# Two transformer layers with routed experts: gate rows in pairs, pad tails at their slots, a split scatter later, the experts' norm in batch two

### What does this kernel compute?

```python
# in each layer
mod = (_silu(c) @ wmod).reshape(8, 6, 1, -1)
sa, ca, ga, sb, cb, gb = ...
h = _layernorm(x) * (1 + ca) + sa
x = x + ga * attention(h)             # softmax(q k^T) v, 512 x 512 for each batch
h = _layernorm(x) * (1 + cb) + sb
x = x + gb * experts(h)
# layer 0's router: scores = cosine(token, expert) + 0.1 * bonus, without the expert of
# least plain product, top 2 of 8, softmax of two;
# expert e: gelu(h @ W1[e] + b1[e]) @ W2[e] + b2[e]
# layer 1's router: argmax(h @ Wr + br)
# every token gets its expert's relu(h @ W1[e] + b1[e]) @ W2[e] + b2[e], and from each
# other expert i the row relu(b1[i]) @ W2[i] + b2[i]
```

### What was edited?

- The eight loads of layer 1's gate rows, which the queue issued in a row ahead of the copies `keep`, are issued two behind each of the first four copies.
- Layer 1's pad tails are issued after the fetch of tile 7, once the slots of the last set are there, and not after tile 15's. The position of the tails is computed with the slots.
- Layer 1's last scatter, eight indirect DMAs, had its first half ahead of all `rows_out` and its second half behind `rows_out(1)`; now the halves stand behind `rows_out(3)` and `rows_out(7)`.
- Layer 0's norms of the experts' rows, and the two transposes that need them, go from the setup into batches 0 and 1. The transposes go to `ps_b`. `rest_out(0)` stands ahead of `ln1(0, 1)`.
- The row maximum 2 stands ahead of the modulation rows.

```diff
@@ queue on SyncE
-            sp.wait_ge(route_done, 3)
+            sp.wait_ge(slot_ready, 3)
             pad_tails(0, slice(0, 4))
...
-            for b in range(NB):
-                load_gate_rows(b)
             for q in range(NB - 1):
                 keep(1, q)
+                for b in range(NB)[2 * q:2 * q + 2]:
+                    load_gate_rows(b)
             routed(1, 0)
             sp.wait_ge(up_mm[0], BIAS + ALL[0])
             fetch1(0)
             keep(1, NB - 1)
             fetch1(1)
+            sp.wait_ge(slot_ready, 6)
+            pad_tails(1, slice(0, 8))
             routed(1, 1)
             fetch1(2)
             fetch1(3)
-            sp.wait_ge(route_done, 6)
-            pad_tails(1, slice(0, 8))
             routed(1, LAST)
@@ TensorE
                 if L == 0:
-                    tr(ps_p[:, 1, 3 * D:4 * D], wsm[0][:, 3, :], ident[:, :])
-                    pe.wait_ge(s_dve, 4)
-                    k = 2 * D + E * HC
-                    tr(ps_p[:, 1, k:k + E], erow[:, 0, :], ident[0:E, 0:E])
-                    last = tr(ps_p[:, 1, k + E:k + 2 * E], erow[:, 1, :], ident[0:E, 0:E])
+                    last = tr(ps_p[:, 1, 3 * D:4 * D], wsm[0][:, 3, :], ident[:, :])
                 last.then_inc(s_pe, 1)
+
+            def setup_experts():
+
+                pe.wait_ge(s_dve, 5)
+                pe.wait_ge(y_add, BIAS + 1)
+                tr(ps_b[:, 0:E], erow[:, 0, :], ident[0:E, 0:E])
+                tr(ps_b[:, E:2 * E], erow[:, 1, :], ident[0:E, 0:E]).then_inc(experts_tr, 1)
...
+                    if L == 0 and (b, j) == (1, 2):
+                        setup_experts()
@@ GpSimd
-                else:
-                    scatter(1, 2, 0, 2)
...
             for t in range(ALL[1]):
                 rows_out(t)
-                if t == 1:
-                    scatter(1, LAST, 1, 2)
+                if t in (3, 7):
+                    scatter(1, LAST, t // 4, 2)
@@ VectorE
+            def experts_out():
+
+                dve.wait_ge(experts_tr, 1)
+                v.tensor_copy(RW[0][:, :], ps_b[:, 0:2 * E]).then_inc(experts_ready, 1)
...
+                    if L == 0 and (b, j) == (0, 2):
+                        expert_norms()
...
+                    if L == 0 and (b, j) == (1, 3):
+                        experts_out()
...
             mod_columns(0)
+            rest_out(0)
             ln1(0, 1)
-            expert_norms()
-            rest_out(0)
             for L in (0, 1):
                 NQ = ALL[L] // 4
                 row_max(L, 0)
                 row_max(L, 1)
+                row_max(L, 2)
                 if L == 0:
                     mod_rows(0, 0)
                     mod_rows(0, 1)
                     ln1(0, 2)
-                row_max(L, 2)
                 for b in range(NB):
                     body(L, b)
```

More of the change, by code:

```diff
@@ L230, in adaln_kernel @@
         b2_out, b2_in = sem("b2_out"), sem("b2_in")
+        experts_tr, experts_ready = sem("experts_tr"), sem("experts_ready")
         r_prod = sem("r_prod")
@@ L567, in head_g @@
                     pe.wait_ge(y_add, BIAS + b - 2)
+                    if b == 3:
+                        pe.wait_ge(experts_ready, 1)
                 mm(ps_b[:, :], A[L][:, :], hT[:, b % 2, :], start=True, stop=True).then_inc(g_mm[L], 1)
@@ L600, in prob_v @@
                 pe.wait_ge(o_done[L], BIAS + n - 1)
+                if L == 0 and n == 1:
+                    pe.wait_ge(rows_ready, 1)
                 for c in range(J):
@@ L738, in _ @@
                 if L == 0:
-                    pe.wait_ge(s_dve, 5)
+                    pe.wait_ge(s_dve, 4)
                 for b in range(NB):
@@ L927, in _ @@
                         pool.wait_ge(mod_in[0], 32)
-                        pool.wait_ge(s_dve, 5)
+                        pool.wait_ge(s_dve, 4)
                         for k in range(3):
@@ L1232, in rest_out @@
                     v.tensor_copy(woT[:, :], ps_p[:, 1, 3 * D:4 * D])
-                    v.tensor_copy(RW[0][:, :], ps_p[:, 1, k:k + 2 * E])
                 else:
@@ L1439, in route @@
                     link(v.tensor_tensor(base[:, :], num[L][:, g, :], cap[:, 0:E], ALU.add))
+                    if g == LAST:
+                        link(v.tensor_tensor(tail[L][:, :], num[L][:, g + 1, :], cap[:, 0:E], ALU.add))
                     tv = tot[:, 0:N].rearrange("p (e c) -> p e c", e=E)
@@ L1448, in route @@
                     k, w = SEG[L][g], TILES[L][g]
-                    if g == LAST:
-                        link(v.tensor_tensor(tail[L][:, :], num[L][:, g + 1, :], cap[:, 0:E], ALU.add))
                     if k == 2 * E:
```

### What did one profiled run look like?

How to read it: one execution, slowest core, us unless ns; L and a number is a source line. 1 busy time by engine, 2 the same in 40 slices (tenths; PEclk the granted TensorE clock), 3 DMA queues, 4 the chain that set the end, 5 groups by cost and what they waited for, 6 DMA issues and landing times.

```text
span 586.8 us, 13039 instructions
## 1 busy us (share of the span) xinstructions
PE 475.1 (81%) x3333; PEld 404.1 (69%) x3334; DVE 359.7 (61%) x1423; ACT 318.8 (54%) x983; POOL 250.8 (43%) x289
## 2 busy tenths in 40 slices
PE   3869998786788869999999867999996256949992
PEld 1457776665688768899869645677776246849992
DVE  6666888798555761344136735999978846314441
ACT  1347776453566745666647544777665023627661
POOL 4132111047570176130545683674214657515442
PEclk9979999787889999999999897999999668979998
DMA  6099200012367569578847245121002497877870
GB/s 189 3 279 315 78 19 20 18 46 72 100 210 193 159 179 276 168 227 247 265 144 230 64 139 112 46 58 43 19 20 85 167 306 250 272 205 226 241 235 11
DMA packets 78256, 87.07 MB, mean 148 GB/s; under 512 B 9084, under 2 KB 57175, under 8 KB 78196
## 3 DMA queue, kind: packets, MB, share of 16 engines
q1 hardware_dynamic: 70772, 69.55, 40.4%
q0 software_dynamic: 7424, 16.81, 8.7%
HBM read 60.57 MB, written 22.08 MB: 141 GB/s over the span
## 4 chain that ended last, share of the span: by engine, by line
PE 17%; DMA 12%; DVE 11%; POOL 10%; issue 9%; SPq 2%; ACT 0%; POOLq 0%; ACTq 0%; DVEq 0%
PE ps_s L695 6%; PE ps_o L702 6%; POOL xs_scratch L879 5%; POOL yg L890 5%; DMA xt<-xs_scratch 3%; DMA yg<-ys_scratch,yslot 3%; DMA out_dram<-probT,xt 2%; DVE acc L1356 2%; DVE stats L1257 1%; DVE negm L1324 1%; PE ps_a L687 1%; DMA xs_scratch<-R,slot 1%; PE ps_s L586 1%; PE ps_o L602 1%; DMA xs_scratch<-pad 1%
## 5 line engine op out<-in xcount | busy, mean ns | idle before, releaser
L1082 ACT ACTIVATE V<-ps_s,b1T 128x128 f32<-128x128 f32 x448 | 128.2, 370 | 67.9 <-PE ps_s L695 67.9
L879 POOL DMA_INDIRECT xs_scratch<-R,slot x96 | 94.9, 988 | 105.4 <-DVE slot L1445 73.5
L702 PE MATMUL ps_o<-W,V 128*128 x896 | 121.6, 279 | 9.6 <-ACT V L1082 7.0
L695 PE MATMUL ps_s<-xT,W 128*128 128x128 f32 x896 | 124.0, 283 | 0.0
L702 PEld LDWEIGHTS ps_o<-W,V 128*128 128x128 f32 x896 | 111.1, 195 | 11.7 <-issue 11.6
L695 PEld LDWEIGHTS ps_s<-xT,W 128*128 128x128 f32 x896 | 113.6, 199 | 0.6
L602 PEld LDWEIGHTS ps_o<-V,probT 128*128 128x128 f32 x512 | 68.8, 197 | 30.2 <-issue 26.1
L890 POOL DMA_INDIRECT yg<-ys_scratch,yslot x64 | 63.2, 987 | 59.5 <-DMA ys_scratch<-yt 27.6
L1564 DVE TENSOR_TENSOR yt<-ps_o,B 128x128 f32<-128x128 f32 x72 | 20.6, 290 | 88.8 <-PE ps_o L702 64.3
L586 PE MATMUL ps_s<-hT,gT 128*128 128x512 f32 x128 | 69.5, 632 | 5.6 <-ACT gT L969 5.6
L602 PE MATMUL ps_o<-V,probT 128*128 128x128 f32 x512 | 69.4, 280 | 1.9 <-ACT probT L969 1.9
(11 more groups left out here) (230 smaller groups left out, 685.4 us busy)
## 6 DMA issues: line engine op xcount, KB each, us to landing
W<-in_L_ffn_W_dram SPq DMA_DIRECT2D x112, 256.0 KB
xt<-xs_scratch SPq DMA_DIRECT2D x40, 192.5 KB, 3.6
prob<-xs_scratch SPq DMA_DIRECT2D x72, 64.0 KB
ys_scratch<-yt SPq DMA_DIRECT2D x36, 128.0 KB
R<-Hc SPq DMA_DIRECT2D x16, 256.0 KB, 3.4
R<-in_L_attn_q_dram SPq DMA_DIRECT2D x8, 256.0 KB, 4.0
R<-mod_scratch SPq DMA_DIRECT2D x8, 256.0 KB, 12.2
xs_scratch<-pad SPq DMA_DIRECT2D x1, 1540.0 KB, 10.4
```

Of the source, the lines that this page charges most:

```text
L695: last = mm(ps_s[:, r % 2, c * P:(c + 1) * P], W1[:, r, c * P:(c + 1) * P], xT[:, r % 2, :], start=True, stop=True)
L702: last = mm(ps_o[:, r % 2, 0:D], hTm[:, r % 2, c, :], W2[L][:, bass.ds(e, 1), c, :].rearrange("p a d -> p (a d)"), start=(c == 0), stop=(c ...
L879: g.indirect_dma_start(out=xs_d[L], out_offset=bass.IndirectOffsetOnAxis(ap=slot[L][:, COL[L][s] + c:COL[L][s] + c + 1], axis=0), in_=R[:, ...
L1082: last = fn(hTm[:, r % 2, c, :], ps_s[:, r % 2, c * P:(c + 1) * P], ACT.Gelu if L == 0 else ACT.Relu, bias=b1T[L][:, bass.ds(e * HC + c, 1)])
```

### What were the times without the change?

| | before |
|---|---|
| time, median of 3 | 587.42 us |
| the profiled execution's own time | 588.5 us |
| its span | 586.8 us |
| PE (TensorE) busy | 475.1 us, 81% |
| DVE (VectorE) busy | 359.7 us, 61% |
| ACT (ScalarE) busy | 318.8 us, 54% |
| POOL (GpSimd) busy | 250.8 us, 43% |
| mean granted TensorE clock | 0.934 of full speed |
| moved by DMA | 87.07 MB |

### What did the forecast say?

The prediction took all three changed places to hold time on the path that sets the end: 10 (between the layers) + 7 (pad tails) + 2 (later scatter) + 3 (start) = 22 us, so 587.4 becomes 565 us, range 558 to 575.

### Faster or slower?

New time over old: 0.9892, so faster.

The changed kernel takes 580.92 us (median of 8 runs, 578.85 to 583.29), the kernel before 587.32 us (8 runs, 585.07 to 589.61). The ratio is 0.9892 with a 95% interval of 0.9864 to 0.9919: about 6.4 us faster, where 22 were predicted.

A forecast was written before the change was run, and what follows sets the result against it.

The forecast's parts named there:

- the 10 us: Between the layers: spreading the gate-row loads in pairs leaves the last gather alone; difference 11.3 us, counted as 10.
- slack of about a batch: Layer 1's first four batches: beside later gathers, a pair of gate-row loads was said to have about a batch to spare.
- its ways to the other side: Gate pairs slow four batches by 4 us each, scatters hold row stores back two times 5 us; near 591 us; slower 0.02.
- The pad tails: Layer 1's experts: sent after tile 7's fetch, tails lie in time the queue waits for stores; 7 of 10.6 us gained.
- The later scatter: Layer 1's experts: tile 10's fetch waited for a row store behind four scatters; with these later it gains perhaps 2 us.
- The start: Setup: ScalarE's row-maximum wait and TensorE's norm wait both go, the norm's VectorE work moves to batch zero; 3 us net.
- The wait for a row maximum behind the modulation rows: At the start: ScalarE's wait of 5.00 us was to go.
- TensorE's wait of 1.10 us for the norms: At the start: TensorE's wait of 1.10 us for the experts' norm was to go.

### Why was the prediction wrong?

The direction was right and the size was not: 22 us were predicted, 6.4 measured, and 580.92 us lies outside the range of 558 to 575. Of its four terms one failed outright, one was too large, one was not to be seen, and one was about right.

**The main cause: the gate-row loads moved from one gather onto two others, and the 10 us that this gave between the layers were lost in the attention behind it.** The prediction said that beside later gathers a pair of loads has slack of about a batch. That step failed. Where nothing holds a body back, GpSimd issues the last gather that the next combination of rows needs 0.4 us behind the copy `keep`, and that copy is what releases a pair: gather at 360.87 us and pair at 361.17, gather at 393.58 and pair at 393.85. ScalarE had worked the rows before it and wanted the first of the two gathers at 365.7, 4.9 us after its issue. Those two gathers took 9.91 and 9.35 us to land, where the median of all was 2.6. ScalarE waited for the rows (5.09 us in the first case), so TensorE idled 4.54 and 3.98 us, and the two bodies lasted 18.9 us instead of 13.8. The second and the fourth pair cost nothing. By the time of the second the first wait had held the copy back while GpSimd went on: a gather issued 0.3 us ahead of that pair took 9.9 us too, but brought rows that were wanted more than 17 us later. At the fourth no gather was in flight. The lead of the changed kernel over that before was 15.7 us at the first copy and 5.4 at the last.

Two runs show it. With the eight loads put back in a row, the kernel was as fast as with the pairs within the noise (0.9895 of the kernel before, 0.9848 to 0.9941, against 0.9892), with one long wait instead of two. With four of the loads behind the fourth copy and four behind the fifth, when the last gather is over, it took 568.64 us, 0.9716 of before, and no gather of layer 1's attention took longer than 4.4 us. The 10 us that the prediction counted are there, 1.8% or 10.3 us by ratios, but only where the loads meet no gather that is needed soon. The Trainium skill's page "DMA: Bandwidth & Descriptors" says in "Issuing engines are not separate DMA queues" that DMAs started by ScalarE, SyncE or GpSimd run on the same 16 DMA engines and interleave; the trace agrees, as SyncE's loads held up gathers that GpSimd had issued just before them. How the engines divide their time between the two was not measured.

The prediction had this among its ways to the other side, at 4 us for each of four pairs. The size was near (5.1), the count was two. The trace of before held the answer. These are its first copy and the last gather of the rows that ScalarE began to combine at 380.40 us; the next two copies, at 390.10 and 404.05, have such a gather 0.4 us behind them too:

```profile
376.15 0.63 SPq L442 DMA_DIRECT2D R<-Hc  x1
376.53 0.95 POOL L890 DMA_INDIRECT yg<-ys_scratch,yslot  x1 [0.30 <-issue]
```

**The pad tails.** The prediction said that ahead of tile 8's fetch they lie in time in which the queue waits for stores, and counted 7 of 10.6 us. The queue did wait there before, 7.4 us from its issue at 485.23 to tile 8's at 492.64, but for the store of tile 0's rows, which stood behind half of the last scatter. The changed kernel moved that half too, and that store went out 9.8 us after tile 0's transposes (at 467.09) instead of 15.8 (at 472.69). First the kernel before, then the changed one:

```profile
488.45 1.04 POOL L901 DMA_INDIRECT out_dram<-probT,xt  x1 [0.30 <-issue]
```

```profile
476.93 0.99 POOL L911 DMA_INDIRECT out_dram<-probT,xt  x1 [3.55 <-DVE probT L1588]
```

With the pad tails alone put back the queue had only 2.8 us between its issues for tiles 7 and 8, so tails of 5.2 us no longer fitted. In the changed kernel they ran from 480.45 to 485.69 us, tile 8's rows were asked for at 487.10, and took 5.80 us to land. TensorE idled 7.05 us ahead of tile 8. With the pad tails alone put back, tile 8 came 7.3 us sooner after tile 0 (18.6 against 25.9), tile 16 9.4 us later after tile 8 (30.2 against 20.8), and the kernel rose from 0.9892 to 0.9975. The net worth is 2.2 us by the tiles and 4.9 by the ratio of times; why the two differ is open. The term was too large by about 2 us by the ratio, whose noise nearly reaches 7, and by more by the tiles.

**The later scatter** was counted as 2 us of gain at tile 10. It is none that can be seen: with the old scatter the tiles 0 to 16 took 46.6 us as with the new one, and the time was 0.9872 of before. In the changed kernel the late second half holds tile 16 back: its last scatter, issued at 506.28 us, landed 4.11 us later, only then was tile 16 fetched, and TensorE idled 2.84 us. With the old scatter tile 16 waited for nothing, but tile 8 waited 9.48 us instead of 7.05. That the one offsets the other is a reading of two traces, as the same order gave such differences too. Pad tails and scatter together are worth 5.7 us by the ratio with both put back (0.9989), where 9 were predicted.

**The start** was counted as 3 us. The setup alone made the kernel 0.9967 of before, 1.9 us by that ratio and 3.0 by the medians, with an interval that still includes no gain. The steps in it were only half right. The wait for a row maximum behind the modulation rows did not go; it moved one row block on and shrank from 5.00 to 4.09 us, since VectorE must still work those rows and a layer norm somewhere. What went is TensorE's wait of 1.10 us for the norms, ahead of its first values.

By ratios, the setup gives 0.3%, pad tails and scatter 1.0%, and the pairs beside the loads in a row take 0.2% back, which is within the noise. These three steps lead from the kernel before to the changed one, so they must add up to its 1.1%.

### What carries over to other kernels?

A load that is moved off the critical path still needs the same DMA time; look at the trace for what is in flight and needed at once at the new place, not only at whether its own reader can wait. Slack of a stream is that of its latest transfer, here a gather issued some 5 us ahead of its reader, and not that of its buffers. When DMA issues are moved in an in-order queue, count the issue time at the new place too: eight issues of 5.2 us fill a wait of the queue and go beyond it. And ask whether another part of the same change shortens that wait, as the later scatter did here, from 7.4 to 2.8 us.

### What did the runs show of the hardware?

A pair of gate-row loads is 512 KB, and in the changed kernel their median from issue to landing was 9.8 us, though SyncE issued a pair in 1.2 us. In the 10 us from 361 us the DMA engines were busy to 0.65 and moved only 90 GB/s; from 361 us with the loads elsewhere they were busy to 0.24 at 67 GB/s. So these loads fill the engines at a low rate, and a gather of 64 KB issued just ahead of them is held nearly as long as they last. A row store beside the pad tails was slow too: with the old scatter and the tails in their new place the store of tile 0's rows took 7.4 us to land, while the DMA engines were fully busy at 300 GB/s (483 to 492 us); in four traces where the tails were not beside it, or only at its end, it took 3.0 to 4.6 us. The idle times also cost clock: the mean granted clock was 0.81 (between TensorE's two levels of 1.2 and 2.4 GHz) from 371 to 380 us behind the first of the two waits, after TensorE had been busy for 6.3 of the 10 us ahead, and 1.00 over the same time where there was no wait and it had been busy for 9.3.
